# One projection for keys and values, two sets of key buffers, the batch loop written out, and a new timetable

## The edit

The KV job becomes six matmuls: 128 weight columns (64 of keys, 64 of values) against the transposed input. ScalarE copies the result to SBUF, with the null value subtracted by a per-partition bias, and copies the key half twice, onto both halves of the partitions; VectorE makes the low parts. At pair 1 of a batch TensorE transposes the whole key-value block in two more transposes, next to the transposes of the probabilities, and ScalarE and VectorE each copy one 64-column tile of values out. Key buffers exist twice, for even and odd batches, so the KV job no longer waits for the last scores of a batch. The loop over batches 2 to 6 is written out, and the semaphore increments that served the loop (`gate`) go. The timetable of batches 1 to 6 has another order; those of the other batches stay.

```diff
 STEADY = [   # (pair, side, job, part, lag of batch, bank)
     (0, "A", "F1", 2, 2, 0), (0, "B", "Q", 3, 0, 1), (1, "A", "F1", 3, 2, 2), (1, "B", "X", 0, -1, 0),
-    (2, "A", "W", 0, 1, 1), (3, "A", "Q", 0, -1, 2), (3, "A", "W", 1, 1, 0), (3, "B", "F2", 0, 2, 1),
-    (4, "B", "Q", 1, -1, 2), (5, "A", "F2", 1, 2, 0), (5, "A", "HT", 0, 1, 1), (6, "A", "F1", 0, 1, 2),
-    (6, "B", "Q", 2, -1, 0), (7, "A", "KV", 0, -1, 1), (7, "A", "F1", 1, 1, 2)]
+    (2, "A", "W", 0, 1, 1), (2, "B", "KV", 0, -1, 2), (2, "B", "W", 1, 1, 0), (3, "B", "Q", 0, -1, 1),
+    (3, "B", "Q", 1, -1, 2), (4, "B", "F2", 0, 2, 0), (5, "A", "F2", 1, 2, 1), (5, "B", "HT", 0, 1, 2),
+    (6, "B", "Q", 2, -1, 0), (7, "A", "F1", 0, 1, 1), (7, "A", "F1", 1, 1, 2)]
...
-        k_h, k_l = sb("k_h", [P, C1 + 1], F32R), sb("k_l", [P, C1 + 1], F32R)
+        k_h, k_l = sb("k_h", [P, 2, C1 + 1], F32R), sb("k_l", [P, 2, C1 + 1], F32R)
...
         def batches(eng, batch):
-            batch(-1)
-            batch(0)
-            batch(1)
-            with eng.Fori(2, B - 1) as b:
+            for b in range(-1, B + 2):
                 batch(b)
-            batch(B - 1)
-            batch(B)
-            batch(B + 1)
...
-        def gate(eng, passed):
-            eng.sem_inc(passed, 1)
...
# ScalarE, job KV
-                    a.activation(k_h[:, 1:C1], G_ps[bank][:, 0:N], ACT.Copy).then_inc(k_hi, 1)
+                    a.activation(kvT[:, :], G_ps[bank][:, 0:N], ACT.Identity,
+                                 bias=kv_bias[:, :]).then_inc(kvT_done, 1)
+                    act.wait_ge(kvT_done, c + 1)
+                    for r in (0, DH):
+                        i = a.activation(k_h[r:r + DH, c % 2, 1:C1], kvT[0:DH, :], ACT.Copy)
+                    i.then_inc(k_hi, 1)
...
# ScalarE, behind its copy of the even head's transposes (VectorE has the same for tile 1 and T_ps[1])
+                if p == 1:
+                    if not (isinstance(b, int) and b == 0):
+                        act.wait_ge(pv_done, COUPLES * b)
+                    a.activation(v_live[:, 0, :], T_ps[0][:, N + P + DH:N + 2 * P], ACT.Copy).then_inc(v_ready, 1)
...
# VectorE, job KV
-                    v.tensor_tensor(k_l[:, 1:C1], bank[:, 0:N], view(k_h[:, 1:C1]), ALU.subtract
-                                    ).then_inc(k_ready, 1)
...
-                    for t in range(TT):
-                        i = v.tensor_tensor(v_next[:, t, :], bank[:, N + t * DH:N + (t + 1) * DH],
-                                            nv_row[:, :], ALU.subtract)
-                    i.then_inc(kv_ready, 1)
+                    for r in (0, DH):
+                        i = v.tensor_tensor(k_l[r:r + DH, c % 2, 1:C1], kvT[0:DH, :], view(k_h[0:DH, c % 2, 1:C1]),
+                                            ALU.subtract)
+                    i.then_inc(k_ready, 1)
...
# TensorE, job KV
                     for kd in range(KD):
-                        three(bank[:, 0:N], wk_h[:, kd, :], wk_l[:, kd, :], xT_h[:, kd, :], xT_l[:, kd, :],
-                              kd == 0, kd == KD - 1)
-                    for t in range(TT):
-                        rows = slice(t * P, (t + 1) * P)
-                        for kd in range(KD):
-                            last = three(bank[:, N + t * DH:N + (t + 1) * DH], xT_h[:, kd, rows],
-                                         xT_l[:, kd, rows], wv_h[:, kd, :], wv_l[:, kd, :],
-                                         kd == 0, kd == KD - 1)
+                        last = three(bank[:, 0:N], wkv_h[:, kd, :], wkv_l[:, kd, :], xT_h[:, kd, :],
+                                     xT_l[:, kd, :], kd == 0, kd == KD - 1)
...
# TensorE, transposes of a pair
+                if p == 2:
+                    pe.wait_ge(v_ready, TT * (b + 1))
...
+                    if p == 1:
+                        pe.wait_ge(kvT_done, b + 1)
+                        last = nc.tensor.transpose(T_ps[i][:, N + P:N + 2 * P], kvT[:, i * P:(i + 1) * P],
+                                                   ident[:, :])
```

More of the change, by code:

```diff
@@ L143, in build @@
         wq_h, wq_l = sb("wq_h", [P, KD, INNER], F32R), sb("wq_l", [P, KD, INNER], F32R)
-        wkv_h, wkv_l = sb("wkv_h", [P, KD, 3 * DH], F32R), sb("wkv_l", [P, KD, 3 * DH], F32R)
-        wk_h, wk_l, wv_h, wv_l = (wkv_h[:, :, 0:P], wkv_l[:, :, 0:P], wkv_h[:, :, P:], wkv_l[:, :, P:])
+        wkv_h, wkv_l = sb("wkv_h", [P, KD, 2 * DH], F32R), sb("wkv_l", [P, KD, 2 * DH], F32R)
         wo_h, wo_l = sb("wo_h", [P, PAIRS, DIM], F32R), sb("wo_l", [P, PAIRS, DIM], F32R)
@@ L169, in build @@
         pT = sb("pT", [P, 8, N + P])
-        v_next = sb("v_next", [P, TT, DH])
+        kvT = sb("kvT", [P, N])
+        kv_bias = sb("kv_bias", [P, 1])
         v_live = sb("v_live", [P, TT, DH])
@@ L189, in build @@
         out_sb = sb("out_sb", [P, TT, DIM])
[L190 to L193, removed]
+        row_sb = sb("row_sb", [P, 2 * DIM])
+        gout_row, b2_row = row_sb[:, 0:DIM], row_sb[:, DIM:2 * DIM]
+        wkv_raw = sb("wkv_raw", [P, KD, 2 * DH])
         col_sb = sb("col_sb", [P, 3 * KD + FM + 2])
@@ L225, in build @@
         wkv_hi, wkv_done = sem("wkv_hi"), sem("wkv_done")
+        kv_zero, kv_biased, kvT_done = sem("kv_zero"), sem("kv_biased"), sem("kvT_done")
         chunk_deq, chunk_hi = sem("chunk_deq"), sem("chunk_hi")
@@ L243, in build @@
         q_hi, k_hi, nk_hi = sem("q_hi"), sem("k_hi"), sem("nk_hi")
-        q_ready, kv_ready, xT_split, hT_split = (
-            sem("q_ready"), sem("kv_ready"), sem("xT_split"), sem("hT_split"))
+        q_ready, xT_split, hT_split = sem("q_ready"), sem("xT_split"), sem("hT_split")
         a_normed, u_ready, out_ready = sem("a_normed"), sem("u_ready"), sem("out_ready")
         emptied = {"F2": out_ready, "W": a_normed, "X": xT_split, "Q": q_ready, "HT": hT_split,
-                   "F1": u_ready, "KV": kv_ready, "BT": b1_done}
+                   "F1": u_ready, "KV": kvT_done, "BT": b1_done}
         x_stats, x_aggr, x_vare, x_rstd, xn_ready = (
@@ L257, in build @@
             sem("tanh_done"), sem("y_ready"), sem("y_hi"), sem("y_split"))
-        dve_passed, pool_passed, pe_passed = sem("dve_passed"), sem("pool_passed"), sem("pe_passed")
         block = ctx.enter_context(nc.Block())
         def batches(eng, batch):
-            batch(-1)
-            batch(0)
-            batch(1)
-            with eng.Fori(2, B - 1) as b:
+            for b in range(-1, B + 2):
                 batch(b)
-            batch(B - 1)
-            batch(B)
-            batch(B + 1)
         def inside(b, lo, hi):
@@ L401, in batch @@
                     wkv_rows = wkv.rearrange("(a p) n -> p a n", p=P)
-                    sp.dma_start(wkv_raw[:, :, DH:], wkv_rows).then_inc(wkv_in, 16)
-                    sp.dma_start(wkv_raw[:, :, 0:DH], wkv_rows[:, :, 0:DH]).then_inc(wkv_in, 16)
+                    sp.dma_start(wkv_raw[:, :, :], wkv_rows).then_inc(wkv_in, 16)
                     load_queries(0)
@@ L460, in convert_mask @@
                     pool.wait_ge(score_bias, H * b)
-                    gate(pool, pool_passed)
                 for a, w in ((1, P), (C0 + 1, N)):
@@ L546, in batch @@
                     g.memset(maskrow[:, 0:CS:C0], 0.0).then_inc(mask_edge, 1)
+                    g.memset(kv_bias[0:DH, :], 0.0).then_inc(kv_zero, 1)
                     g.memset(ident[:, :], 0.0).then_inc(ident_zero, 1)
@@ L628, in high @@
                 elif kind == "KV":
-                    if not first:
-                        act.wait_ge(scores_done, H * c)
-                    a.activation(k_h[:, 1:C1], G_ps[bank][:, 0:N], ACT.Copy).then_inc(k_hi, 1)
+                    if first:
+                        act.wait_ge(kv_zero, 1)
+                        act.wait_ge(kv_biased, 1)
+                    else:
+                        act.wait_ge(trans_done, PAIRS * (c - 1) + 2)
+                        act.wait_ge(k_ready, c)
+                        if c > 1:
+                            act.wait_ge(scores_done, H * (c - 1))
+                    a.activation(kvT[:, :], G_ps[bank][:, 0:N], ACT.Identity,
[4 more added lines that the diff above has]
+                    i.then_inc(k_hi, 1)
             def hidden(j, c):
@@ L722, in batch @@
                     act.dma_start(bias[:, lo:hi, :], bias_rows[:, lo:hi, :]).then_inc(bias_in[0], 16)
-                    act.dma_start(row_sb[:, :], rows.broadcast_to([P, 2 * DIM + DH])).then_inc(rows_in, 16)
+                    act.dma_start(row_sb[:, :], rows.broadcast_to([P, 2 * DIM])).then_inc(rows_in, 16)
                     act.wait_ge(cols_in, 16)
-                    a.activation(k_h[:, 0:C1 + 1:C1], nk_col.broadcast_to([P, 2]), ACT.Copy).then_inc(nk_hi, 1)
-                    act.wait_ge(wkv_in, 32)
+                    for i in range(2):
+                        a.activation(k_h[:, i, 0:C1 + 1:C1], nk_col.broadcast_to([P, 2]), ACT.Copy).then_inc(nk_hi, 1)
+                    a.activation(kv_bias[DH:P, :], nv_col[DH:P, :], ACT.Copy, scale=-1.0).then_inc(kv_biased, 1)
```

(36 more changed lines are left out.)

## The computation

```python
xn = layernorm(x, g_in)                       # x: (8, 256, 256)
q = (xn @ Wq).reshape(b, n, H, DH).transpose(0, 2, 1, 3) * scale   # H = 16, DH = 64
kv = xn @ Wkv                                 # Wkv: (256, 128)
k, v = kv[..., :DH], kv[..., DH:]
k = concatenate([null_k, k]); v = concatenate([null_v, v])
sim = einsum('bhid,bjd->bhij', q, k) + bias   # then causal mask and key mask
out = einsum('bhij,bjd->bhid', softmax(sim), v)
h = layernorm(out.reshape(b, n, INNER) @ Wo, g_out)
# feed-forward: layernorm, @ w1 (256 -> 1024), silu, @ w2 (1024 -> 256), two residuals
```

## Where the time went without the edit

| what | value |
|---|---|
| median of 3 runs | 417.01 us (416.51 to 417.08) |
| the profiled execution's own time | 412.96 us |
| its span in the profile | 411.1 us |
| TensorE matmuls (PE) busy | 384.4 us, 94% of the span |
| VectorE (DVE), ScalarE (ACT), GpSimd (POOL) busy | 287.8, 284.3, 304.0 us |
| chain of work that ended last, by engine | PE 64%, DVE 14%, issue 6%, POOL 6%, ACT 5%, DMA 2% |

### Its profile

One profiled execution on the slowest core, in us unless ns is written; L12 is line 12 of the kernel. 1 busy time (PEld: TensorE's weight loads), 2 busy tenths in 40 slices (PEclk: granted clock), 3 DMA queues, 4 the chain that ended last, 5 costly groups with the idle time before them and its releaser, 6 DMA issues.

```text
span 411.1 us, 11223 instructions
## 1 busy us (share of the span) xinstructions
PE 384.4 (94%) x3500; PEld 345.6 (84%) x3500; DVE 287.8 (70%) x1036; ACT 284.3 (69%) x873; POOL 304.0 (74%) x417
## 2 busy tenths in 40 slices
PE   7587987979999999999999999999999999889996
PEld 7476866868899888988899888998898989768995
DVE  2757777677966778486966688486966785567554
ACT  3487698578875879478866879478866795577122
POOL 4299789579976799659976799569966898477244
PEclk9889999999999999999999999999999999989999
DMA  7673611000100110010000110011000010000000
GB/s 206 215 301 105 191 40 29 27 2 2 32 2 14 40 29 0 0 51 19 9 0 13 38 29 0 0 51 29 0 0 17 9 28 2 14 14 27 2 26 27
DMA packets 13036, 16.86 MB, mean 41 GB/s; under 512 B 2384, under 2 KB 11344, under 8 KB 12880
## 3 DMA queue, kind: packets, MB, share of 16 engines
q1 hardware_dynamic: 12432, 15.78, 11.8%
q10 hardware_dynamic: 576, 0.73, 0.6%
HBM read 14.41 MB, written 2.10 MB: 40 GB/s over the span
## 4 chain that ended last, share of the span: by engine, by line
PE 64%; DVE 14%; issue 6%; POOL 6%; ACT 5%; DMA 2%; DVEq 0%; POOLq 0%; SPq 0%; ACTq 0%
PE G_ps L1110 14%; PE G_ps L1112 11%; PE G_ps L1111 11%; PE S_ps L1207 9%; PE O_ps L1241 9%; PE T_ps L1222 7%; DVE score L944 2%; DMA scratch<-in_wq 2%; POOL y_l L519 2%; DVE o_l L965 2%; DVE scratch L844 2%; POOL score L529 2%; DVE q_l L823 1%; POOL score L489 1%; DVE pT L959 1%
## 5 line engine op out<-in xcount | busy, mean ns | idle before, releaser
L658 ACT ACTIVATE score<-score,neg_max 128x129 f32<-128x129 f32 (+1 forms) x256 | 113.4, 447 | 12.0 <-DVE neg_max L944 11.4
L489 POOL TENSOR_TENSOR score<-maskrow,bias 128x386 f32<-128x386 f32 x128 | 119.0, 951 | 1.7 <-POOL maskrow L463 1.1
L944 DVE CUSTOM_DVE_ANT_0 score<-S_ps,score 128x129 f32<-128x129 f32 (+1 forms) x256 | 76.3, 353 | 44.5 <-PE S_ps L1207 41.3
L529 POOL TENSOR_SCALAR score<-score,rdenom 128x128 f32<-128x128 f32 (+1 forms) x128 | 66.3, 530 | 30.6 <-DVE rdenom L952 28.8
L667 ACT ACTIVATE score<-score,rdenom 128x128 f32<-128x128 f32 (+1 forms) x128 | 51.1, 448 | 33.6 <-DVE rdenom L952 33.6
L1222 PE MATMUL T_ps<-ident,score 128*128 128x128 f32 x384 | 53.5, 276 | 8.1 <-POOL score L529 7.8
L1222 PEld LDWEIGHTS T_ps<-ident,score 128*128 128x128 f32 x384 | 43.2, 141 | 10.7 <-issue 9.5
L1241 PE MATMUL O_ps<-pT,v_live 128*64 128x256 f32 (+1 forms) x512 | 50.0, 338 | 0.0
L658 ACT ACTIVATION_READ_ACCUMULATOR score<-score,neg_max 128x1 f32 x256 | 48.4, 189 | 0.0
L1207 PE MATMUL S_ps<-k_h,q_h 64*128 64x130 f32 (+1 forms) x256 | 42.7, 329 | 5.7 <-DVE neg_max L944 3.7
L1241 PEld LDWEIGHTS O_ps<-pT,v_live 128*64 128x64 f32 x512 | 32.3, 139 | 14.9 <-issue 4.6
(11 more groups left out here) (112 smaller groups left out, 1119.1 us busy)
## 6 DMA issues: line engine op xcount, KB each, us to landing
xs<-in_x SPq DMA_DIRECT2D x8, 256.0 KB, 2.9
scratch<-in_q SPq DMA_DIRECT2D x4, 512.0 KB, 3.6
scratch<-in_s SPq DMA_DIRECT2D x4, 512.0 KB, 5.4
scratch<-in_x SPq DMA_DIRECT2D x8, 256.0 KB, 2.8
out_rows<-out_sb SPq DMA_DIRECT2D x16, 128.0 KB, 1.7
bias<-in_bias_rows SPq DMA_DIRECT2D x1, 1544.0 KB, 7.6
scratch<-in_wo SPq DMA_DIRECT2D x2, 512.0 KB, 3.6
bias<-in_bias_rows SPq DMA_DIRECT2D x1, 772.0 KB, 10.4
```

Source lines behind the costliest of these rows:

```text
L489: g.tensor_tensor(score[:, h % RING, :], maskrow[:, :], bias[:, h, :], ALU.subtract).then_inc(score_bias, 1)
L529: i = g.tensor_scalar(score[:, s, c:c + w], score[:, s, c:c + w], rdenom[:, s, qt:qt + 1], 1.0, ALU.mult, ALU.mult)
L658: a.activation(score[:, s, c:c + w], score[:, s, c:c + w], ACT.Exp, bias=neg_max[:, s, qt:qt + 1], scale=-1.0, accum_out=denom[:, s, qt:qt ...
L944: v.tensor_tensor_reduce(out=score[:, s, c:c + w], in0=S_ps[i][:, s0:s0 + w], in1=score[:, s, c:c + w], scale=1.0, scalar=3.0e38, op0=ALU. ...
```

## Measured

The kernel now needs 0.55% more time.

The changed kernel takes 417.68 us (median of 20 runs, 414.48 to 420.66); the kernel before, timed beside it, takes 415.47 us (20 runs, 413.01 to 418.35). The ratio is 1.0055, with a 95% interval of 1.0033 to 1.0077: slower by about half a per cent. The profiled execution took 414.83 us, with a span of 413.0 us; that is 1.9 us more than the 411.1 us of before.

What follows compares the result with a forecast made beforehand. TensorE was taken to set the pace in the loop: 7.6 us of value matmuls off, 1.4 us of transposes added, about -6.2 us; 1.5 us back in batch 1; net -4.7, so 412.3 us, 8 chances in 10 for 407.5 to 416.5.

Steps and rivals of the forecast that it cites:

- A microsecond of matmul issue taken away is a microsecond of time: In the loop TensorE sets the pace, busy 41.94 of 42 us, so matmul issue removed there shortens the time equally.
- The twelve value matmuls per batch: On TensorE, each KV job loses about 1.26 us of queue time; six jobs in batches 1 to 6 give 7.6 us off.
- the two added transposes: On TensorE, two more transposes per batch cost about 0.2 us; seven batches of them cost 1.4 us.
- strongest way to be wrong: Two GpSimd splits on pair 7 delay the next batch's transposes 1.3 us in six batches: 7.8 us back, about 420 us.
- The chance of 0.13 for a slower kernel: Probability given to the whole kernel becoming slower: 0.13, against 0.81 for faster by over 0.2% and 0.06 for within 0.2%.
- I give 1.5 us back: In batch 1, lag 2 feed-forward jobs don't exist and transposes of pairs 4 and 5 come up early: 1.5 us lost.
- I give the written-out loop next to nothing: Writing out the loop over batches gains next to nothing, since TensorE shows no gap there.
- The first KV job gains nothing: Ahead of the first scores, the 1.26 us saved are eaten by a longer chain of copies and splits.
- the extra copies fit into idle time: The added copies on ScalarE and VectorE fit into those engines' idle quarter.

## Looking back

### Why the prediction missed

The forecast was 412.3 us, faster by about 1.1%, and the kernel became slower by 0.55%. The main cause is two places in the new timetable where TensorE waits for GpSimd: 0.97 us in each batch of the steady stretch, and 3.32 us in batch 1 with a fall of the clock behind it. They took back more than the removed matmuls and the written-out loop gave. With one GpSimd split moved out of the first of these places the kernel took 0.9867 of the time of before; with dummy work on TensorE in the long waits of batches 0 and 1 it took 0.9943.

**"A microsecond of matmul issue taken away is a microsecond of time": the step that failed.** It held for TensorE's queue as it was before. The twelve value matmuls per batch, 1.26 us, did go, and the two added transposes cost about 0.2 us, as forecast. But the period of a batch (mean of batches 3 to 6) fell by 0.28 us only, from 45.69 to 45.41, and writing out the loop of the kernel before, with only the loop's semaphore increments left out besides, already gains 0.32 us: of the shorter projection nothing was left. The new order puts two feed-forward jobs on pair 7, so GpSimd has two splits of 1.27 us in a row ahead of the next batch's first normalising, and the transposes of pair 0 wait 0.97 us in each of batches 2 to 6. With one of the two splits moved behind that normalising, and nothing else changed, the period fell to 44.19 us and the kernel took 410.41 us, 0.9867 of before (0.9785 to 0.9948). That period is 1.50 us below the old one; less the 0.32 us of the loop, 1.18 us are left for the shorter projection, close to the 1.06 us that the forecast had counted on. GpSimd was busy for only 33.1 of 42 us; what mattered was not its sum but its order at one place. The Trainium skill (GPSIMD Engine Reference, "Engine selection") sends elementwise work on two inputs to VectorE, since GpSimd takes about twice as long; this trace agrees, with 1.29 us for such a split of 128x512 on GpSimd and 0.68 us for one of the same size on VectorE.

**The forecast named this as its strongest way to be wrong.** It described two splits ahead of pair 0's normalising, with 1.3 us in each of six batches and a time of about 420 us, but put nothing of it into its sum; measured were 0.97 us in five batches and 0.35 us in the sixth. The chance of 0.13 for a slower kernel was low for what the trace of before showed. At the turn of the batch GpSimd had one gap of 0.32 us, and pair 0's normalising ended 0.23 us ahead of the transposes. A second split of 1.29 us had 0.55 us of room, which leaves, as an estimate from these three numbers, a wait of about 0.7 us.

**"I give 1.5 us back" in batch 1: right place, wrong size.** Batch 1 lost 3.4 us against before; with its share of the removed matmuls the forecast had it at a loss of 0.4 us. It saw that the feed-forward jobs of two batches back don't exist there, and that the transposes of pair 4 would come up early; they waited 3.32 us. What it left out is the clock. Behind this wait TensorE came back at 1.2 GHz, and behind two shorter ones, of 2.60 and 2.51 us, its clock fell as well. With dummy transposes that kept TensorE busy through these waits, the wait ahead of pair 4 was as long as without them, yet batch 1 took 42.91 instead of 45.66 us and the kernel 412.98 us, 0.9943 of before (0.9909 to 0.9976). So 2.75 us of batch 1 were the clock, in the two executions compared. With the old order in batch 1 alone, the wait ahead of pair 4 and the fall behind it went, batch 1 took 42.03 us and the kernel 414.37 us, 0.999 of before (0.9957 to 1.0022): the order is the origin of both. The two other falls are not its doing: waits of 2.6 us, and of 1.7 to 2.5 us, stand in their places with the old order too. The Trainium skill (TensorE: Matmul & The Clock Gate, "HAM oscillation — how this bites in real kernels") describes work that starts cold behind an idle gap; the trace agrees, with six transposes in 1.51 us behind the gap instead of 0.85.

**"I give the written-out loop next to nothing": wrong.** Written out alone, the kernel before took 413.66 us, 0.9947 of its time (0.9908 to 0.9985). The forecast argued that TensorE showed no gap, from 41.94 busy microseconds of 42. A matmul counts as 0.28 us long while the next one starts 0.12 us after it, so gaps of up to 0.16 us can't be seen in that sum; the written-out program took out two at the output projection (steps of 0.35 and 0.22 us).

**The first KV job gains nothing: right, nearly.** The first scores started 0.27 us earlier; the wait for the keys grew from 1.03 to 2.42 us.

**Not the cause: the new order as such.** With the order of before in all batches and all else as changed, the kernel took 421.80 us, 1.0193 of before (1.011 to 1.0276), because the scores of each batch then waited 1.1 us for the longer chain of key copies and splits. The new path needs the early KV job. That the extra copies fit into idle time, as forecast, holds in the steady batches only with it.

Left open: the split moved, the old order in batch 1 and the dummies were not tried together. Each batch's time comes from one profiled execution per kernel, and batch 0 alone ranged from 44.2 to 46.8 us among the variants that leave it unchanged, with a clock that fell at other places. Batch 1 too differs among kernels whose instructions are the same up to there: 45.66 and 44.51 us in the new order, 42.03 and 44.03 us in the old one. So its 3.4 us are known to about two microseconds. Nor did the old order in batch 1 give back all that was lost by then: batch 2 started at 104.2 us with it, at 105.4 us in the changed kernel and at 101.7 us before. At that start the scores wait 2.2 us for the longer chain of keys; what else is in the rest stays open.

### What to carry to other kernels

When work leaves the engine that sets the pace, ask which engine is next at every place, in its own order of instructions: a queue that is busy 79% on average (33.1 of 42 us) held up the chain because two of its jobs had been put in a row. Read off how long ahead of its use each result is ready; here it was 0.23 us. A timetable made for full batches must be read again for the first ones, where some of its jobs are missing; a wait of a few microseconds there can be paid twice, once as idle time and once as work at a lowered clock. Overlapping durations make a matmul engine look full: count the steps from start to start before ruling out gaps.

### What the runs showed of the hardware

- Dummies that start in time keep the clock, and late ones don't: 29 transposes from the start of the wait held 1.00 through it, while the lot that came after 2.21 us of idle time ran at 0.22 us each and stretched batch 1 to 47.59 us.
- The clock in the first batches differs between executions: around 34 to 40 us it was 1.00 in the profile of the changed kernel and 0.72 in that of the kernel with the old order in batch 1, whose instructions are the same up to there; batch 0 took 44.21 and 46.75 us.
- Taking work away lengthened a wait: at the end of batch 0, where the KV job is shorter now, the wait ahead of pair 6's transposes was 2.60 us instead of 1.51. The granted clock in 54 to 60 us was 0.81 instead of 1.00; but in the kernel before with its loop written out it was 0.86 there, behind a wait of 1.34 us, so the wait alone doesn't decide.
- A loop that the engines run with register counters, with its semaphore increments, cost about 0.3 us per turn of 45.7 us against the same work written out, on a stretch where TensorE looked 99.9% busy.
